# The last turn of a pipelined attention stage, rewritten as straight code with its own order

## What was changed

Z is the last group, Z1 and Z2 the two before it. The turn of Z stops after the weighted values of Z1, and a new function on each engine, `last_turns`, holds the rest in its own order, in place of the three draining turns. The scores of Z go to another bank and in front of its values. The statistics of Z are taken in two halves. The router's transposes of Z read the normalised rows, and the factor of `cb` is put on behind them by ScalarE (a new column table `cb_col`, made in the prologue); VectorE multiplies the stored rows itself. ScalarE makes the high part of the first weights and clears `xh`; VectorE makes the low part once the slot table is stored. Expert 0's part of the table is loaded by itself.

```diff
 # TensorE
+        def last_turns():
+            scores(Z, t1_last)
+            router(Z2)
+            for s in range(GS):
+                pe.wait_ge(av_taken, 4 * Z1.n + s + 1)
+                values(s)
+                if s == 0:
+                    pe.wait_ge(parts_out, Z2.n + 1)
+                    turn_parts()
+                elif s == 1:
+                    ranks(Z2)
+                elif s == 2:
+                    pe.wait_ge(lg_step, Z2.n + 1)
+                    pe.wait_ge(prob_ready, Z.n + 1)
+                    turn_probs()
+            pe.wait_ge(pt_split, Z.n + 1)
+            pe.wait_ge(grows_in[Z.par], 16 * (Z.half + 1))
+            for s in range(GS):
+                pe.wait_ge(u_split, 4 * Z.n + s + 1)
+                attend(Z, s)
+            pe.wait_ge(h2_ready, 4 * Z1.n + 4)
+            for k in range(KC):
+                pe.wait_ge(av_taken, 4 * Z.n + k + 1)
+                for s in range(GS):
+                    last = pe.transpose(big[k][:, chunk(s)], h2[Z1.par][:, s, chunk(k)], ident[:])
+                last.then_inc(h2t_full, 1)
+            router(Z1)
+            pe.wait_ge(parts_out, Z1.n + 1)
+            turn_parts()
+            for s in range(GS):
+                if s == GS - 1:
+                    ranks(Z1)
+                pe.wait_ge(xn2_done, 4 * Z.n + s + 1)
+                for k in range(KC):
+                    last = pe.transpose(big[k][:, chunk(s)], h2[Z.par][:, s, chunk(k)], ident[:])
+                    if s == GS - 1:
+                        last.then_inc(h2t_full, 1)
+            router(Z)
+            pe.wait_ge(parts_out, Z.n + 1)
+            pe.wait_ge(lg_step, Z1.n + 1)
+            turn_parts()
+            ranks(Z)
...
 # ScalarE
+        def last_turns():
+            empty_parts(Z2)
+            exps(Z, t1_last)
+            router_exp(Z2)
+            empty_u(Z, 0)
+            act.wait_ge(ln2_rstd, 2 * Z1.n + 2)
+            normalise2(Z1, 0)
+            normalise2(Z1, 1)
+            empty_u(Z, 1)
+            normalise2(Z1, 2)
+            normalise2(Z1, 3)
+            empty_u(Z, 2)
+            probs_high(Z)
+            empty_u(Z, 3)
+
+            act.wait_ge(w1_in[0], 16)
+            act.wait_ge(gt_full, 4 * NG)
+            act.activation(w1_hi[0][:], raw[0][:], ACT.Copy).then_inc(w1_hi_done, 1)
+            act.wait_ge(s_full, NG)
+            for j in range(GS):
+                act.activation(xh[:, j, :].rearrange("p (a b) -> p a b", b=P),
+                               ident[:].unsqueeze(1).to_broadcast([P, KC, P]), ACT.Copy, scale=0.0).then_inc(xh_cleared, 1)
+            for k in range(KC):
+                act.wait_ge(h2t_full, 4 * Z1.n + k + 1)
+                act.activation(h2t[:, k, :], big[k][:, :], ACT.Identity,
+                               bias=sb_col[:, k, batch_of(Z1):batch_of(Z1) + 1]).then_inc(h2t_done, 1)
+            empty_parts(Z1)
+            act.wait_ge(ln2_rstd, 2 * Z.n + 2)
+            normalise2(Z, 0)
+            normalise2(Z, 1)
+            act.wait_ge(ln2_rstd, 2 * Z.n + 4)
+            normalise2(Z, 2)
+            normalise2(Z, 3)
+            router_exp(Z1)
+            for k in range(KC):
+                act.wait_ge(h2t_full, 4 * Z.n + k + 1)
+                act.activation(h2t[:, k, :], big[k][:, :], ACT.Identity,
+                               bias=sb_col[:, k, batch_of(Z):batch_of(Z) + 1],
+                               scale=cb_col[:, k, batch_of(Z):batch_of(Z) + 1]).then_inc(h2t_done, 1)
+            empty_parts(Z)
+            router_exp(Z)
...
 # VectorE
+        def last_turns():
+            largest(Z, t1_last)
+            route_logits(Z2)
+            probabilities(Z)
+            values_low(Z, 0)
+            values_low(Z, 1)
+            route_slots(Z2)
+            values_low(Z, 2)
+            probs_low(Z)
+            values_low(Z, 3)
+            dve.wait_ge(h2_stored[Z.par], 16 * Z.half)
+            dve.wait_ge(xr_in[Z.par], 16 * (Z.half + 1))
+            residual(Z, 0)
+            residual(Z, 1)
+            dve.wait_ge(xn2_done, 4 * Z.n)
+            half_stats(Z, 0)
+            residual(Z, 2)
+            residual(Z, 3)
+            half_stats(Z, 2)
+            route_logits(Z1)
+            route_slots(Z1)
+            dve.wait_ge(h2t_full, 4 * Z.n + 4)
+            for s in range(GS):
+                dve.tensor_tensor(h2[Z.par][:, s, :], h2[Z.par][:, s, :], cb_tab[:, batch_of(Z), :], ALU.mult) \
+                    .then_inc(h2_ready, 1)
+            route_logits(Z)
+            route_slots(Z)
...
-        dve.memset(xh[:], 0.0).then_inc(rows_cleared, 1)
-        split_w1(0, 0, 0)
-
-
-        dve.wait_ge(table_in, 16)
+
+        for par in range(2):
+            dve.wait_ge(scattered[par], 16 * GS * (NG // 2))
+        dve.wait_ge(w1_hi_done, 1)
+        dve.tensor_tensor(w1_lo[0][:], raw[0][:], w1_hi[0][:].bitcast(F32), ALU.subtract).then_inc(w1_split, 1)
+
+
+        dve.wait_ge(first_in, 16)
...
 # GpSimd
+        def last_turns():
+            scatter(Z2)
+            for lo in (0, 2):
+                both = slice(lo, lo + 2)
+                pool.wait_ge(ln2_ready, 2 * Z.n + lo + 2)
+                pool.tensor_tensor(RS2[:, both], VE2[:, both], half_neg[:, both], ALU.pow).then_inc(ln2_rstd, 1)
+                pool.wait_ge(ln2_rstd, 2 * Z.n + lo + 1)
+                pool.tensor_tensor(NR2[:, both], MN2[:, both], RS2[:, both], ALU.mult).then_inc(ln2_rstd, 1)
+            scatter(Z1)
+            store_h2(Z)
+            scatter(Z)
...
 # SyncE
-        sp.dma_start(table[:], table_dram.rearrange("(e p j) c -> p e j c", p=P, j=GS)).then_inc(table_in, 16)
+        slots = table_dram.rearrange("(e p j) c -> p e j c", p=P, j=GS)
+        sp.dma_start(table[:, 0:1, :, :], slots[:, 0:1, :, :]).then_inc(first_in, 16)
+        sp.dma_start(table[:, 1:E, :, :], slots[:, 1:E, :, :]).then_inc(table_in, 16)
```

More of the change, by code:

```diff
@@ L347, in quadrant @@
         return pro_bank(q)[j * QUAD:j * QUAD + rows, :]
-    LAST_POOL_SEG = GS - 1
+    Z3, Z2, Z1, Z = (Group(NG // 2 - 2 + q // 2, q % 2) for q in range(4))
     POOL_MADE = 9
@@ L485, in w2_block @@
             return w2_flat[bass.ds(e * H + b * HB, HB), :].rearrange("(c p) d -> p c d", p=P)
+        load_w1((0, 0), 0)
+        for n in range(NG - 2, NG):
+            iteration(Group(n // 2, n % 2), True, True, False)
         sp.wait_ge(s_full, NG)
         sp.wait_ge(qc_raw, 4 * NG)
-        load_w1((0, 0), 0)
         load_w2((0, 0), 0)
@@ L658, in _ @@
         g_tile(Group(0, 0), 3)
+        pe.wait_ge(mod_fixed, 2)
         bank_free(SCOL)
-        for k in range(KC):
-            last = pe.transpose(pro_bank(SCOL)[:, k * NBATCH:(k + 1) * NBATCH], modr[:, SB, chunk(k)],
-                                ident[0:NBATCH, 0:NBATCH])
+        for i, row in enumerate((SB, CB)):
+            for k in range(KC):
+                at_col = (i * KC + k) * NBATCH
+                last = pe.transpose(pro_bank(SCOL)[:, at_col:at_col + NBATCH], modr[:, row, chunk(k)],
+                                    ident[0:NBATCH, 0:NBATCH])
         product(SCOL, last)
@@ L693, in ranks, with turn_parts, turn_probs, attend @@
             last.then_inc(pos_full, 1)
-        def iteration(i, cur, prev, prev2, nxt, prev3):
+        def turn_parts():
+            for s in range(GS):
+                last = pe.transpose(pt_bank[:, chunk(s)], logit_parts[:, chunk(s)], ident[:])
+            last.then_inc(lg_full, 1)
+        def turn_probs():
+            for s in range(GS):
+                last = pe.transpose(pt_bank[:, chunk(s)], prob[:, s, :], ident[:])
+            last.then_inc(pt_full, 1)
+        def attend(g, s):
+            split3(pe, big[s][:, :], pt_hi[:, s, :], pt_lo[:, s, :], u_hi[:, s, :], u_lo[:, s, :], True, False)
+            pe.matmul(big[s][:, :], seg_sel[:, s, :], grows[g.par][:], start=False, stop=True).then_inc(av_full, 1)
@@ new lines, in values, with router @@
+        def values(s):
+            for k in range(KC):
+                last = split3(pe, big[s][:, :], ht_hi[:, k, chunk(s)], ht_lo[:, k, chunk(s)], v_hi[:, k, :],
+                              v_lo[:, k, :], k == 0, k == KC - 1)
+            last.then_inc(u_full, 1)
+        def router(g):
+            pe.wait_ge(h2t_done, 4 * g.n + 4)
+            for k in range(KC):
+                last = pe.matmul(lg_bank[k * QUAD:(k + 1) * QUAD, :], wg_s[:, k, :], h2t[:, k, :],
+                                 start=True, stop=True)
+            last.then_inc(parts_full, 1)
@@ new lines, in scores @@
+        def scores(g, bank):
+            pe.wait_ge(gt_done, 4 * g.n + 4)
+            for s in range(GS):
+                for k in range(KC):
+                    last = pe.matmul(bank[:, chunk(s)], gt[:, k, chunk(s)], ht[g.par][:, k, chunk(s)],
+                                     start=(k == 0), stop=(k == KC - 1))
+            last.then_inc(s_full, 1)
+        def last_turns():
[19 more added lines that the diff above has]
+            pe.wait_ge(h2_ready, 4 * Z1.n + 4)
```

(107 more changed lines are left out.)

131 lines of the change are left out of this document (55 added, 76 removed).

## The computation

```python
# x: (4, 2048, 512); 16 experts, capacity 512 tokens each; D = 512, H = 2048
h = layernorm(x) * (1 + ca) + sa
# segments of 128 rows: softmax(Q K^T) V inside a segment, plus one row of global attention per segment
x = x + ga * attention(h)
h = layernorm(x) * (1 + cb) + sb
score = softmax(h @ Wg + bg)                 # router, 16 experts
gate, idx = max(score), argmax(score)
pos = rank of the token within its expert    # kept if pos < 512
y = relu(buf @ W1 + b1) @ W2 + b2            # buf: the rows of h gathered by expert
out = x + gb * y[idx, pos] * gate
```

## Baseline

| | us |
|---|---|
| median of 3 runs | 1865.91 |
| the profiled execution's own time | 1863.25 |
| its span | 1861.6 |
| TensorE busy (share of the span) | 1787.6 (96%) |
| VectorE busy | 1170.0 (63%) |
| ScalarE busy | 828.2 (44%) |
| GpSimd busy | 803.4 (43%) |

### Profiler output for the unedited kernel

How to read it: one execution, slowest core, us unless ns; L and a number is a source line. 1 busy time by engine, 2 the same in 40 slices (tenths; PEclk the granted TensorE clock), 3 DMA queues, 4 the chain that set the end, 5 groups by cost and what they waited for, 6 DMA issues and landing times.

```text
span 1861.6 us, 28129 instructions
## 1 busy us (share of the span) xinstructions
PE 1787.6 (96%) x9125; PEld 1486.2 (80%) x9142; DVE 1170.0 (63%) x1879; ACT 828.2 (44%) x1323; POOL 803.4 (43%) x664
## 2 busy tenths in 40 slices
PE   8999999999999469999999999998998999999998
PEld 3688888888888358889888888887888888888886
DVE  4577788788787653546545454548648796455862
ACT  2544544554554332334434233346446464334542
POOL 2134455445443421424444241426547766233632
PEclk9999999999999789999999999999999999999999
DMA  8444654654663634443543434345454555434622
GB/s 282 145 133 132 187 136 126 191 135 124 193 180 115 158 114 145 137 163 130 182 156 130 147 134 171 117 144 182 159 185 166 201 198 184 144 118 164 220 82 68
DMA packets 146362, 287.54 MB, mean 154 GB/s; under 512 B 17889, under 2 KB 18477, under 8 KB 146310
## 3 DMA queue, kind: packets, MB, share of 16 engines
q1 hardware_dynamic: 115338, 221.27, 34.0%
q0 software_dynamic: 30976, 65.64, 13.9%
HBM read 237.71 MB, written 67.49 MB: 164 GB/s over the span
## 4 chain that ended last, share of the span: by engine, by line
PE 91%; DVE 2%; issue 2%; ACT 2%; POOL 1%; DMA 1%; POOLq 0%; DVEq 0%; ACTq 0%; SPq 0%
PE bank L332 27%; PE bank L334 26%; PE bank L333 26%; PE bank L781 3%; PE bank L723 2%; PE bank L601 1%; PE bank L824 1%; PE bank L590 1%; PE bank L539 1%; PE bank L773 1%; PE bank L753 1%; POOL yo L1675 0%; DMA out_dram<-yo,tok_x 0%; DVE h_lo L1451 0%; PE bank L734 0%
## 5 line engine op out<-in xcount | busy, mean ns | idle before, releaser
L1451 DVE TENSOR_TENSOR h_lo<-h_f,h_hi 128x512 fp32r<-128x512 f32 x256 | 220.3, 882 | 356.4 <-ACT h_f L1100 356.2
L1099 ACT ACTIVATE h_hi<-bank,b_col 128x512 fp32r<-128x512 f32 x256 | 176.4, 689 | 594.1 <-PE bank L334 579.6
L332 PE MATMUL bank<-bt_hi,w_hi 128*128 128x512 f32 (+4 forms) x1024 | 359.7, 351 | 9.0 <-DVE w_lo L1422 4.4
L333 PE MATMUL bank<-bt_lo,w_hi 128*128 128x512 f32 (+4 forms) x1024 | 358.5, 350 | 0.0
L334 PE MATMUL bank<-bt_hi,w_lo 128*128 128x512 f32 (+4 forms) x1024 | 358.4, 350 | 0.0
L332 PE MATMUL bank<-w_hi,h_hi 128*128 128x512 f32 x832 | 326.6, 393 | 1.0 <-issue 0.8
L333 PE MATMUL bank<-w_lo,h_hi 128*128 128x512 f32 x832 | 324.8, 390 | 0.0
L334 PE MATMUL bank<-w_hi,h_lo 128*128 128x512 f32 x832 | 324.7, 390 | 0.0
L332 PEld LDWEIGHTS bank<-bt_hi,w_hi 128*128 128x128 f32 x1024 | 193.4, 189 | 35.1 <-issue 9.4
L333 PEld LDWEIGHTS bank<-bt_lo,w_hi 128*128 128x128 f32 x1024 | 193.5, 189 | 20.8
L334 PEld LDWEIGHTS bank<-bt_hi,w_lo 128*128 128x128 f32 x1024 | 193.5, 189 | 20.1
(11 more groups left out here) (266 smaller groups left out, 3130.4 us busy)
## 6 DMA issues: line engine op xcount, KB each, us to landing
raw<-in_L_ffn_W_dram SPq DMA_DIRECT2D x128, 1024.0 KB, 7.0
xa<-in_L_attn_x_dram SPq DMA_DIRECT2D x16, 1024.0 KB, 5.4
xr<-in_L_attn_x_dram SPq DMA_DIRECT2D x16, 1024.0 KB, 8.3
h_rows<-sb_tab SPq DMA_DIRECT2D x16, 1024.0 KB, 10.3
out_dram<-xr SPq DMA_DIRECT2D x16, 1024.0 KB, 12.1
h_rows<-h POOLq DMA_DIRECT2D x16, 1024.0 KB, 9.5
b_bc<-in_L_ffn_b_dram SPq DMA_DIRECT2D x16, 256.0 KB, 6.2
wm_a<-in_L_wmod_dram SPq DMA_DIRECT2D x2, 1024.0 KB, 10.6
```

The costliest lines, as they stand in the source:

```text
L332: pe.matmul(o, a_hi, b_hi, start=start, stop=False)
L333: pe.matmul(o, a_hi, b_lo, start=False, stop=False)
L1099: act.activation(h1_hi[b % 2][:, j, :], h_bank[j][:, :], ACT.Relu, bias=bias)
L1451: dve.tensor_tensor(h1_lo[b % 2][:, j, :], h1_f[:, j, :], h1_hi[b % 2][:, j, :].bitcast(F32), ALU.subtract) \
```

## Timing with the edit

About level: a run takes 0.3% less time than it did.

The changed kernel takes 1860.7 us (median of 7 runs, 1859.21 to 1861.86), the kernel before 1865.99 us (7 runs, 1864.88 to 1867.67). The ratio is 0.997 with a 95% interval of 0.996 to 0.9981: 5.3 us faster, not the 11.2 us that were forecast. A second series of the same kernel gave 1861.21 us against 1866.89 us, ratio 0.9966 (0.9951 to 0.998).

What follows compares the result with a forecast made beforehand. TensorE was taken to bound the kernel nearly everywhere, but to wait on a serial chain where the change acts. Gains of 5.8, 1.8 and 3.6 us summed to 11.2 us, giving 1854.7 us, between 1850.5 and 1859.5.

Steps and rivals of the forecast that it cites:

- the three gains: Last scores ahead of the values 5.8 us, transposes and statistics net 1.8 us, last group's table stores 3.6 us.
- loading expert 0's part of the table by itself: Between the table's load and expert 0's first matmul: expert 0's own load gives perhaps 0.3 us.
- the late row store: Store of the last normalised rows starts closer to the last table stores and may hold them up 1 us.
- the first one: Last scores to expert 0's first matmul: shortening this serial chain should shorten the whole, since later experts keep TensorE busy.
- The scores ahead of the values: Last group: softmax runs under the values, weighted values follow directly at about 611.8 instead of 617.63; 5.8 us gained.
- Transposes, statistics and router: Last group's transposes mostly done early, half the statistics overlapping the residual, against ScalarE's copies and earlier router; net 1.8 us.
- The table stores: Last group's slot-table stores: moving VectorE's clearing and splitting away gives four in about 5 us, not 8.6; 3.6 us gained.
- From the table's load to the first matmul: Stretch from the slot table's load to expert 0's first matmul: stays 13.7 us.
- The prologue's wait: A wait in the prologue, counted against the gain; in the strongest no-gain case it costs several microseconds.

## Review

### Why the prediction was right about the direction and wrong about the time

The direction held and the size did not: 1854.7 us was predicted, 1850.5 to 1859.5, and 1860.7 us was measured, 5.3 us faster in place of 11.2. Those 11.2 us are the three gains alone, 5.8, 1.8 and 3.6 us. The forecast's own smaller terms, 0.3 us for loading expert 0's part of the table by itself and 1 us against it for the late row store, are not in its sum, and with them it would have been 10.5 us.

**The main cause of the measured outcome.** The serial chain from the weighted values of the last group but one to expert 0's first matmul fell from 79.2 to 70.5 us, by two parts above all: the last scores ahead of the last values (26.6 to 22.2 us between two groups' weighted values), and VectorE's long instructions taken away from the last table stores (9.8 to 6.1 us). Each was undone by itself: with the scores behind the values the chain was 73.3 us and the kernel took 1862.4 us, with VectorE clearing and splitting the first weights during the last table stores it was 74.1 us and 1863.3 us. Of these 8.7 us the experts gave 4.4 back by the profiles, 2.0 of them because TensorE's clock was still at half when expert 0 began.

**The step that failed** is the first one: that whatever shortens the chain shortens the whole, since the experts keep TensorE busy. The work behind the chain is not of fixed length. The clock had been at 0.50 since the last router in the changed kernel and was low for the first 4 to 5 us of expert 0. Its first two hidden blocks, the same 96 matmuls, took 24.0 us at a mean clock of 0.91, and 21.9 us at 1.00 before. With 48 matmuls that nobody reads keeping TensorE busy while the last table stores ran and the table was read back, and nothing else changed, the two blocks took 21.9 us again, the transposes ahead 2.55 us for 3.65, and the kernel 1858.2 us. The Trainium skill, "TensorE: Matmul & The Clock Gate", section "HAM oscillation — how this bites in real kernels", describes such waits between stretches of matmuls that leave the next stretch to start cold. The traces agree: behind the wait of 16.4 us the first expert matmul took 0.80 us, and 0.51 us with TensorE kept busy.

**The scores ahead of the values: 5.8 us forecast, 4.4 measured.** The forecast let the weighted values follow directly on the values, at 611.8 us, and TensorE was in fact free at 611.7 us, counted from the start of the kernel before. But it then waited 1.44 us. VectorE did the slots of an earlier group in front of the low part of the probabilities, and two of those operations took 1.2 us each while GpSimd multiplied, 0.16 us when they came behind its multiplications. With the low part put ahead of the slots, the stretch took 20.6 us for 22.2, that is 6.0 us gained: the forecast had left this queue out.

**Transposes, statistics and router: 1.8 us forecast, 1.0 measured.** To the last router it is 2.4 us less, more than forecast. From there to the first store it is 1.3 us more, because eight router matmuls took 1.94 us for 1.08 and the four transposes 1.12 us for 0.63, at half the clock. With 23 unread matmuls in the gaps ahead, besides the 48, the router took 1.06 us and that stretch 8.0 us, as before the change. The forecast took these rows as they stood in the kernel before, without asking at which clock they would run.

**The table stores: 3.6 us forecast, 3.7 measured.** This term was right, in size and cause. The Trainium skill, "SBUF — State Buffer", section "SBUF: two separate sides", says that GpSimd cannot write its descriptors while VectorE holds their shared port in a fast copy. This case agrees for the copy: a store took 3.72 us beside a clear and a copy, 1.08 us without. The clear comes into it too, as the last section shows.

**From the table's load to the first matmul: unchanged forecast, 0.5 us more measured.** The first table slice did bring the gather nearer to the load (3.4 us for 4.2), but the rows landed later after it: 6.3 us from the first gather to the transposes, 5.0 before. In the changed kernel the rest of the table, a bias and 1 MB of weights are issued just ahead of that gather, the weights 1.1 us ahead of it; before, the same bias and weights were issued too, the weights 2.8 us ahead. That these hold it up is argued, not shown.

**The late row store** was feared to cost 1 us and cost nothing in the changed kernel, where the table's load follows the last table store by 2.1 us, as before. In three variants whose last table stores came sooner relative to it, the load followed by 2.9 to 3.5 us, 0.7 to 1.4 us later, which fits a wait for the row store; no run moved that store alone. **The prologue's wait**, also feared, cost 0.1 us.

Together: the terms up to the first matmul missed by 1.4, 0.8, -0.1 and 0.5 us, 2.6 in all before rounding, and what lies behind by 4.4. That would give 4.2 us of gain; the medians give 5.3. Of the 4.4, the 2.0 of the cold start are shown. The other 2.4 us are not isolated by a run, and the profiles say only where they lie. The second expert takes 1.0 us more, with two idles ahead of results matmuls (starts 0.90 and 0.96 us apart, where 0.46 at most stood before). The tenth takes 1.5 us more, of which 0.3 come back in the eleventh. The rest is 0.2 us in the fifth; the eighth takes 1.5 us more too, but the ninth gives them back. In the tenth the same 281 or 282 matmuls are busy for longer at a lower clock. Its window before, then changed (clock third from the end):

```profile
1373.90:1423.30 49.40, 43.74 (x281) 39.01 (x279) 38.18 (x36) 30.71 (x44) 28.03 (x18) 1.00 0.51 182
```

```profile
1371.40:1422.30 50.90, 45.23 (x282) 40.52 (x280) 39.88 (x38) 30.73 (x44) 30.05 (x18) 0.97 0.53 188
```

In both kernels TensorE waits 2.2 us there for VectorE's part of the weights. Why the clock falls in one and not in the other stays open.

### What to carry to other kernels

When a change shortens a wait of TensorE ahead of a long stretch of matmuls, ask at which clock that stretch will start: the idle time around it and the gain have to be priced together, and unread matmuls in the wait are a cheap test. Look at each engine's queue around the moved work, since moving one thing forward helps only as far as nothing slower stands before its next step. And keep VectorE's long clears and copies away from the moment when GpSimd issues the stores or gathers that everybody waits for.

### What the runs showed of the hardware that was not expected

The length of the same work behind the same chain moved with the clock's state: two hidden blocks took 21.9 us when the clock was back at their start and 23.8 to 24.0 us when it was not, and which of the two a kernel without unread matmuls got changed together with shifts of one to three microseconds elsewhere, the late or early start of the kernel among them. In one of the eight profiles, the one with the most unread matmuls, the blocks' matmuls took 21.9 us and an unexplained idle brought the stretch to 24.9. The start of the kernel comes in two lengths, 591.0 to 591.6 and 593.2 to 594.0 us to the same point, over kernels with the same instructions there. VectorE's clear with zero, which reads nothing, slowed a GpSimd store too: the store of 3.72 us began at 646.65 us beside the clear (646.69 to 648.45), and the copy that followed began only at 648.38 us, when the 0.97 us of an undisturbed store would have been over. With the clear put back among the stores it was the same, 3.83 us. The next store took 2.03 us beside the subtraction that makes the low part. Behind the clear, in the kernel before:

```profile
648.38 1.15 DVE L1420 CAST w_hi<-raw 128x2048 fp32r<-128x2048 f32 x1
649.57 2.29 DVE L1422 TENSOR_TENSOR w_lo<-raw,w_hi 128x2048 fp32r<-128x2048 f32 x1
650.67 2.03 POOL L1603 DMA_INDIRECT slot_table<-pay,slot_i  x1 [0.30 <-issue]
```
